# Graph network on one core: inner bias of the dense network moved from a product of ones to two evictions of ScalarE

## What was changed

`bs1` is loaded as two columns of 128 (`d_bias`). The product of the bias with ones that opened each half of `h_product` is gone, and the first of the six products starts the sum. `h_high` now evicts each half twice, both with the bias: once rounded into `d_hT`, once at full precision into `d_full`, which shares the memory of `e_res`. `h_low` is the difference of these two, both in on-chip memory; before, it read the sum in PSUM. Three semaphores of a small reordering step become one, and the first loads of `e_res` in the second layer wait until the last low part is made.

```diff
+        d_bias = sb("d_bias", [P, 2])
+        d_full = e_res.rearrange("p b d -> p (b d)")
...
@@ block.sync
             sp.dma_start(b0_all[:, :], ...).then_inc(b0_in, 16)
+            for m in range(2):
+                sp.dma_start(d_bias[:, m:m + 1], a["L1_gnn_bs1"][m * P:(m + 1) * P].rearrange("(p o) -> p o", o=1)).then_inc(b0_in, 16)
...
@@ def load_res(t)
+                    if t < EB:
+                        sp.wait_ge(hT_lo, 2 * GROUPS)
...
@@ block.gpsimd
-            pool.wait_ge(b0_in, 16)
+            pool.wait_ge(b0_in, 48)
...
@@ block.scalar
             act.wait_ge(prep_done, 6)
+            act.wait_ge(b0_in, 48)
...
@@ def h_high(g, m)
                 act.wait_ge(h_psum, 2 * g + m + 1)
-                nc.scalar.activation(d_hT[:, g % 2, HI, m * GROUP:(m + 1) * GROUP], h_use(g, m), ACT.Relu).then_inc(hT_hi, 1)
+                nc.scalar.activation(d_hT[:, g % 2, HI, m * GROUP:(m + 1) * GROUP], h_use(g, m), ACT.Relu, bias=d_bias[:, m:m + 1])
+                if g:
+                    act.wait_ge(hT_lo, 2 * (g - 1) + m + 1)
+                nc.scalar.activation(d_full[:, m * GROUP:(m + 1) * GROUP], h_use(g, m), ACT.Relu, bias=d_bias[:, m:m + 1]).then_inc(hT_hi, 1)
...
@@ def h_low(g, m)
                 c = slice(m * GROUP, (m + 1) * GROUP)
-                nc.vector.scalar_tensor_tensor(d_hT[:, g % 2, LO, c], h_use(g, m), 0.0, d_hT[:, g % 2, HI, c].bitcast(F32),
-                                               ALU.max, ALU.subtract).then_inc(hT_lo, 1)
+                nc.vector.tensor_tensor(d_hT[:, g % 2, LO, c], d_full[:, c], d_hT[:, g % 2, HI, c].bitcast(F32),
+                                        ALU.subtract).then_inc(hT_lo, 1)
...
@@ def h_product(g, m)
-                nc.tensor.matmul(h_use(g, m), bias_mm[:, 0, o:o + P], ones_bf[:, :], start=True, stop=False)
                 for d, w in PASSES:
                     for kk in range(2):
                         last = nc.tensor.matmul(h_use(g, m), w_qs[0][:, w, kk, o:o + P],
                                                 d_x1T[:, g % 2, d, kk * GROUP:(kk + 1) * GROUP],
-                                                start=False, stop=(d, w, kk) == (HI, HI, 1))
+                                                start=(d, w, kk) == (LO, HI, 0), stop=(d, w, kk) == (HI, HI, 1))
```

More of the change, by code:

```diff
@@ L169, in build @@
         rows_known, m_step = sem("rows_known"), sem("m_step")
-        r_step, r_ends, r_cin, r_rows = sem("r_step"), sem("r_ends"), sem("r_cin"), sem("r_rows")
+        r_step, r_bank = sem("r_step"), sem("r_bank")
         x_loaded, y_stored = sems("x_loaded"), sems("y_stored")
@@ L962, in last_slots @@
                 elif n == 1:
-                    dve.wait_ge(r_ends, 1)
+                    dve.wait_ge(r_bank, 1)
                     step = chain(dve, r_step, 3, 4)
@@ L969, in last_slots @@
                 elif n == 2:
-                    dve.wait_ge(r_cin, 1)
+                    dve.wait_ge(r_bank, 2)
                     nc.vector.tensor_copy(m_cin[:, :], T_BANK[0][0:TILES, 0:64]).then_inc(r_step, 1)
@@ L975, in last_slots @@
                 else:
-                    dve.wait_ge(r_rows, 1)
+                    dve.wait_ge(r_bank, 3)
                     nc.vector.tensor_scalar(dst_at[:, :], T_BANK[0][:, 0:TILES], float(SLOTS), None, ALU.add).then_inc(rows_known, 1)
@@ L1288, in last_slots @@
                 if n == 0:
-                    nc.tensor.transpose(T_BANK[0][:, 0:TILES], m_end[:, :], ident[0:TILES, 0:TILES]).then_inc(r_ends, 1)
+                    nc.tensor.transpose(T_BANK[0][:, 0:TILES], m_end[:, :], ident[0:TILES, 0:TILES]).then_inc(r_bank, 1)
                 elif n == 1:
-                    nc.tensor.matmul(T_BANK[0][0:TILES, 0:64], m_in[:, :], ident[0:64, 0:64], start=True, stop=True).then_inc(r_cin, 1)
+                    nc.tensor.matmul(T_BANK[0][0:TILES, 0:64], m_in[:, :], ident[0:64, 0:64], start=True, stop=True).then_inc(r_bank, 1)
                 else:
-                    nc.tensor.transpose(T_BANK[0][:, 0:TILES], r_last, ident[0:TILES, 0:TILES]).then_inc(r_rows, 1)
+                    nc.tensor.transpose(T_BANK[0][:, 0:TILES], r_last, ident[0:TILES, 0:TILES]).then_inc(r_bank, 1)
             for i in range(EDGE_STEPS):
```

## The program it belongs to

```python
x = layernorm(x + L0(x, edge_attr_256, src, dst))          # gather, 512x256 product, scatter-sum, scale, + h_bias
x = layernorm(x + L1(x, edge_index, edge_attr_128))        # two layers:
#   h   = relu(attention(x) + x @ Ws1 + bs1)               # attention only reaches nodes that are an edge's dst
#   out = attention(h) + h @ Ws2 + bs2
# x is 50000 x 256 float32; 12500 edges, sorted by dst; edge features 128 and 256 wide
```

## Where the time went without the edit

| | |
|---|---|
| median of 3 runs | 2422.66 us |
| profiled execution | 2429.17 us, span 2427.4 us |
| TensorE busy over the span | 2130.9 us (88%), mean granted clock 0.917 |
| VectorE busy | 1938.7 us (80%) |
| ScalarE busy | 1398.5 us (58%) |
| GpSimd busy | 1432.2 us (59%) |
| product of the inner bias, line 1209 | 196 times 128x512, median 390 ns from start to modelled end |
| high part of h, line 651 | 196 times, median 581 ns |
| low part of h, line 875 | 196 times, median 691 ns |

### Its profile

One profiled execution on the slowest core, in us unless ns is written; L12 is line 12 of the kernel. 1 busy time (PEld: TensorE's weight loads), 2 busy tenths in 40 slices (PEclk: granted clock), 3 DMA queues, 4 the chain that ended last, 5 costly groups with the idle time before them and its releaser, 6 DMA issues. The chain is left out here.

```text
span 2427.4 us, 46360 instructions
## 1 busy us (share of the span) xinstructions
PE 2130.9 (88%) x12226; PEld 1717.2 (71%) x12226; DVE 1938.7 (80%) x6669; ACT 1398.5 (58%) x3397; POOL 1432.2 (59%) x1510
## 2 busy tenths in 40 slices
PE   4999998999999998899999997667799999985553
PEld 4888887888888887788888786444477777762221
DVE  7999998999999998777777777788556665668997
ACT  4776776777777777566666564444333333324443
POOL 7888876887544443666666661434444444426886
PEclk9999999999999999899999999777799999995555
DMA  7665664665655544455555553688555555546674
GB/s 198 178 189 173 197 191 136 190 184 182 192 190 188 184 156 141 147 172 169 174 176 172 158 176 120 215 248 254 170 166 167 167 166 166 166 137 178 204 204 121
DMA packets 303029, 428.59 MB, mean 177 GB/s; under 512 B 47428, under 2 KB 204240, under 8 KB 302768
## 3 DMA queue, kind: packets, MB, share of 16 engines
q1 hardware_dynamic: 262768, 335.62, 44.2%
q0 software_dynamic: 40000, 90.00, 13.3%
HBM read 244.82 MB, written 182.53 MB: 176 GB/s over the span
## 5 line engine op out<-in xcount | busy, mean ns | idle before, releaser
L641 ACT ACTIVATE d_x<-d_x,d_rs 128x256 f32<-128x256 f32 x784 | 407.8, 600 | 93.6 <-DVE d_rs L845 93.6
L1347 PE MATMUL bank<-w_qs,e_inT 128*128 128x512 f32 (+1 forms) x1800 | 435.6, 383 | 0.0
L456 POOL TENSOR_TENSOR d_x<-d_x,b_all 128x1024 f32<-128x1024 f32 x98 | 241.2, 2461 | 201.0 <-DMA d_x<-in_x 199.9
L1410 PE MATMUL bank<-e_rhs,e_eq 128*128 128x260 f32 x400 | 205.9, 611 | 169.6 <-DVE e_z L1157 112.2
L1347 PE MATMUL bank<-w_kv,e_inT 128*128 128x512 f32 x1200 | 347.8, 425 | 0.0
L1212 PE MATMUL bank<-d_x1T,w_qs 128*128 128x512 f32 x1176 | 347.2, 441 | 0.0
L1233 PE MATMUL bank<-w_qs,d_hT 128*128 128x256 f32 x2352 | 346.4, 298 | 0.0
L1347 PEld LDWEIGHTS bank<-w_qs,e_inT 128*128 128x128 f32 x1800 | 308.3, 191 | 41.2
L1233 PEld LDWEIGHTS bank<-w_qs,d_hT 128*128 128x128 f32 x2352 | 311.2, 194 | 2.9 <-issue 0.8
L743 ACT ACTIVATE e_sv<-bank 128x256 f32<-128x256 f32 x200 | 77.2, 386 | 395.6 <-PE bank L1347 395.6
L1014 DVE TENSOR_TENSOR e_inT<-bank,e_inT 128x512 fp32r<-128x512 f32 x200 | 137.8, 689 | 209.2 <-ACT e_inT L707 205.0
(11 more groups left out here) (171 smaller groups left out, 4833.8 us busy)
## 6 DMA issues: line engine op xcount, KB each, us to landing
self_val<-e_sv SPq DMA_DIRECT2D x200, 256.0 KB, 2.6
c_in<-self_val SPq DMA_DIRECT2D x200, 256.0 KB, 3.7
d_x<-in_x SPq DMA_DIRECT2D x98, 512.0 KB
out<-d_x SPq DMA_DIRECT2D x97, 512.0 KB, 3.3
e_row<-in_dst_rows SPq DMA_DIRECT2D x300, 64.0 KB, 4.4
e_attr<-in_attr SPq DMA_DIRECT2D x100, 128.0 KB
z_table<-c_in SPq DMA_DIRECT2D x100, 128.0 KB, 4.6
z_table<-e_z SPq DMA_DIRECT2D x100, 128.0 KB
```

Source lines behind the costliest of these rows:

```text
L456: nc.gpsimd.tensor_tensor(v, v, b0_all[:, None, :].to_broadcast([P, J, D]), ALU.add).then_inc(x_biased, 1)
L641: last = nc.scalar.activation(v, v, ACT.Identity, bias=d_rs[:, 1, which, j:j + 1], scale=d_rs[:, 0, which, j:j + 1])
L1347: last = nc.tensor.matmul(out_, cols(e_inT[:, t % 2, d, :], first + kk), w[:, p, kk, col:col + width], start=False, stop=(d, p, kk) == (HI ...
L1410: nc.tensor.matmul(TOT_BANK[t % TB][:, 0:CW], e_eq[:, t % EB, :], e_rhs[:, t % EB, :], start=True, stop=True).then_inc(c_tot, 1)
```

## Measured

New time over old: 1.0343, so slower.

The changed kernel took 2505.76 us (median of 4 runs, 2501.74 to 2507.86) against 2422.39 us before: ratio 1.0343, 95% interval 1.0328 to 1.0358, which is 83 us slower. The profiled execution took 2507.86 us and has a span of 2506.0 us.

A forecast was written before the change was run, and what follows sets the result against it. The loop of VectorE and ScalarE was to become the bound: 0.5 us of new wait less 0.2 us of lost wait a group, 26 us over 88 groups, taken as 15 us of loss; 2437 us, range 2398 to 2456.

The forecast's parts named there:

- TensorE would be freed by 0.45 us a group, 40 us if it alone set the pace: Dense groups beside the first edge pass: two 512-column products fewer per group, 0.22 us each, free 40 us over 88 groups.
- VectorE would wait for the second eviction: VectorE's low part of the second half starts at about 710.7 instead of 710.20: 0.5 us of new wait a group.
- the wait for TensorE would vanish: VectorE loses its waits for TensorE in the dense groups, 18.2 us in all, 0.2 us a group.
- rival in which VectorE's gaps absorb this wait: VectorE's other gaps absorb the 0.5 us, TensorE stays the bound: 2383 us; faster by over 0.2% given 0.27.
- ScalarE has the room, its order matters: Two added ScalarE evictions a group, 0.54 us each, fit its slack; what matters is their place ahead of VectorE's low part.
- The net 0.3 us a group, 26 us, would be cut to 15: VectorE-ScalarE loop 0.3 us a group longer, 26 us over 88 groups; edge steps without a dense group recover some: 15 us loss.
- The low part itself: VectorE's low part of h: the prediction forecast a later start, about 710.7 instead of 710.20, and gave no change of its length.

## Review

### Why the prediction was wrong: right in direction, with one cost left out

The kernel became 83 us slower. Two costs of about equal size made it so, and a smaller gain stood against them. (The high part of h is its rounded value, the low part the difference from it, made by VectorE; an eviction is ScalarE's copy out of PSUM. Where the low part was read from PSUM without the product of ones, it lacked the bias, which changes its values and not its size.)

| cost or gain | told by | us |
|---|---|---|
| VectorE waits for the second eviction | two evictions (2458.7 us) against one (2405.7 us), low part read from PSUM and no product of ones in both | +53 |
| low part with both inputs in on-chip memory | changed kernel (2505.8 us) against the same with the low part read from PSUM (2458.7 us) | +47 |
| product of ones gone, bias in the one eviction | this alone (2405.7 us) against the kernel before on that chip (2425.3 us) | -20 |

The three steps share their kernels, so that they add up to about the whole (+80 of +83; the kernel before took 2425.3 us in the one set of runs and 2422.4 in the other) is no check of them. The first two are good to some 10 us each, as the kernel that they share ranged from 2449.6 to 2467.2 us. The prediction said 2437 us, 15 us slower, with a range up to 2456.

**TensorE would be freed by 0.45 us a group, 40 us if it alone set the pace.** Held as a bound. The size of 0.22 us for a product was taken from a row of weight loads; the products themselves bear it out, as the seven products of one half of h, the bias product first, take 1.63 us from one start to the next, 0.23 us each:

```profile
705.62 0.38 PE L1209 MATMUL bank<-ones_bf,bias_mm 128*128 128x512 bf16 x1
...
707.25 0.39 PE L1209 MATMUL bank<-ones_bf,bias_mm 128*128 128x512 bf16 x1
```

With one eviction and no product the kernel gained 20 us. VectorE had been nearly as late as TensorE, with 187 of 200 us busy, and TensorE's idle time from 60 to 960 us rose from 20 to 40 us: about half of the time freed went into waiting.

**VectorE would wait for the second eviction, behind the normalisation that waits for its own factors, 0.5 us a group; the wait for TensorE would vanish, 0.2 us a group.** The mechanism was right and the first size low. VectorE's idle time ahead of the low part grew from 28.0 to 86.4 us, 0.6 us a group over 98 groups, where 0.5 was forecast. The term was computed from an eviction without a bias operand in memory (0.58 us); with one it takes 0.67 us, twice in a row. The rival in which VectorE's gaps absorb this wait, 2383 us, falls with it: even without the second eviction the kernel took 2405.7 us. The Trainium skill, "ScalarE: Activation LUTs", section "What ACT_TABLE_LOAD costs", says that each per-partition pointer operand adds about 93 ns; the medians here, 581 and 669 ns, agree. VectorE's idle time ahead of the addition of y, where it waits for TensorE, fell from 21.9 to 5.4 us, as forecast.

**ScalarE has the room, its order matters.** Right, and shown: the same number of activations, placed behind the normalisation where nobody waits for them, gave 2406.2 us, against 2405.7 us without them and 2458.7 us with them ahead of the low part (16 and 20 us less, and 33 us more, than the kernel before on the same chip).

**The net 0.3 us a group, 26 us, would be cut to 15 since edge steps without a dense group let VectorE catch up.** This step failed. With both evictions and the low part from PSUM, which is the case that this sum describes, the kernel was 33 us slower than before, more than the full 26. The discount of 11 us rested on no row.

**The low part itself.** This is the step that failed most. The sum had no term for it; it kept the operation at 0.69 us when its input moved from PSUM to on-chip memory. That is the missing term, 47 of the 69 us of the miss: its mean rose from 689 to 948 ns, 50.8 us in all, since single ones took up to 3611 ns. Nearly all of the excess is in those that meet GpSimd's 2.4 us bias addition. Of the 196 low parts of the changed kernel 41 overlap an addition; 26 of these took 1.0 to 3.6 us, and each of the 26 ended 0.55 to 0.56 us after the addition did. In the kernel before, with one input in PSUM, the longest of 196 took 694 ns; with the operand moved back to PSUM in the changed kernel 41 low parts overlapped an addition as well, and the longest took 693 ns; with GpSimd's instruction cut from 2.4 to 0.74 us the longest fell to 1255 ns; and moving the operand alone, in the kernel before, cost 22 us. The Trainium skill, "SBUF — State Buffer", section "Who interferes with whom", says that a VectorE instruction with two inputs in SBUF contends with a GpSimd instruction that reads SBUF, and one with at most one such input, outside the modes with two ports, does not; all four measurements agree.

The trace of the kernel before already held this. The tiny operation by which VectorE makes the factors of the normalisation has two inputs in on-chip memory; its lengths there are, min/median/max in ns:

```profile
L845 DVE SCALAR_TENSOR_TENSOR d_rs<-d_mv,d_rs x102: 166/167/2435, 34.3 to 1723.5; 128x8 f32<-128x8 f32 x102
```

and one of its long ones ends with GpSimd's addition (GpSimd is done at 35.40, VectorE at 35.43; of the seven that took over 250 ns six overlap an addition, and each of the six ends 0.03 to 0.04 us after it):

```profile
33.02 2.38 POOL L456 TENSOR_TENSOR d_x<-d_x,b_all 128x1024 f32<-128x1024 f32 x1
34.28 1.15 DVE L845 SCALAR_TENSOR_TENSOR d_rs<-d_mv,d_rs 128x8 f32<-128x8 f32 x1
```

What stays open: how the two engines come to lie in time, which decides how many low parts are caught. The excess was 50.8 us in the changed kernel and 20.9 us where the operand alone was moved, so the 47 us hold for this order of work and not for the operand as such. It is also open why the kernel with the short GpSimd instruction gained 61 us, more than its low parts shrank (45.3 us).

### What to carry to other kernels

Moving an operand of VectorE from PSUM to on-chip memory is no neutral change while GpSimd works on on-chip memory beside it: look for operations there whose longest is many times the median, and price the new ones by that. When two engines hand work to and fro each tick, instructions put ahead of a hand-over can set the pace though their engine has room: here two of 0.67 us a group cost 53 us over 98 groups, 0.54 us a group, and as many placed where nobody waits for them cost 4 us or less. A product taken from the busiest engine pays only until the next engine's wait begins: here 20 us of an estimated 40.

### What the runs showed of the hardware

- The length of a VectorE operation with two inputs in on-chip memory is not its own: 128x8 elements took 0.17 us or up to 2.4 us, 128x512 took 0.69 or up to 3.6 us, the long ones nearly all beside GpSimd's addition. The record of such an operation holds the blocked time as busy time, so the busy time of VectorE rose (1938.7 to 1983.6 us) with no operation added to it.
- The order of the starts in the profile did not tell who was blocked: a low part of 3.59 us starts at 126.09, GpSimd's addition at 126.75 and ends at 129.13, and it was the low part that ended last, by 0.55 us. Of the low parts that start 0.4 to 0.7 us ahead of an addition in the changed kernel, seven were held and three were not. What tells is the end.
- It works both ways. GpSimd's addition, 2.40 us in the median, took 2.75 us in the changed kernel at 700.33, where a low part had begun 0.20 us ahead of it and took its usual 0.69 us. Of the eleven additions that began beside such a short low part, ten took 2.50 to 2.91 us; with the low part read from PSUM none of the 98 took over 2.44 us.

```profile
700.13 0.69 DVE L885 TENSOR_TENSOR d_hT<-e_res,d_hT 128x512 fp32r<-128x512 f32 x1 [0.80 <-ACT e_res L661]
700.33 2.75 POOL L462 TENSOR_TENSOR d_x<-d_x,b_all 128x1024 f32<-128x1024 f32 x1 [4.10 <-DMA d_x<-in_x]
```

GpSimd's addition with the low part from PSUM (min/median/max ns):

```profile
L462 POOL TENSOR_TENSOR d_x<-d_x,b_all x98: 2349/2402/2436, 13.0 to 1540.7; 128x1024 f32<-128x1024 f32 x98
```

- Reading on-chip memory instead of PSUM made an undisturbed low part no shorter: the median is 691 ns in the kernel before and in the changed one, though the instruction changed with the operand (`scalar_tensor_tensor` to `tensor_tensor`).
